# Mixture of experts: the second group of tiles is turned and routed within the first group's up products

**Profile.** The page is one execution under the profiler, slowest core; times in us unless marked ns, Lnnn a source line. Parts: engine busy times, 40 slices in busy tenths (PEclk is TensorE's granted clock), DMA queues, the critical chain, the costliest instruction groups (busy, mean ns, idle before and its releaser), DMA issues. The chain is left out here.

```text
span 2291.6 us, 37401 instructions
## 1 busy us (share of the span) xinstructions
PE 1991.9 (87%) x12497; PEld 1190.9 (52%) x12497; DVE 1390.1 (61%) x3145; ACT 1127.3 (49%) x2852; POOL 659.6 (29%) x938
## 2 busy tenths in 40 slices
PE   6779999879996888846999997887999999699997
PEld 3434455434443555634666665565666666244444
DVE  5468889644432655576666665554666665567752
ACT  4325555544431566332555553433666665267762
POOL 7444441100002441300111101723443332533312
PEclk8859999989997789877999999986999999599996
DMA  1043231096661331101000000001000000443321
GB/s 35 17 99 84 49 82 43 12 213 150 149 149 35 91 80 33 28 10 38 1 1 1 1 1 19 14 21 49 2 1 1 1 1 1 110 97 90 71 40 26
DMA packets 120575, 111.81 MB, mean 49 GB/s; under 512 B 55703, under 2 KB 93124, under 8 KB 118084
## 3 DMA queue, kind: packets, MB, share of 16 engines
q1 hardware_dynamic: 87108, 108.39, 20.1%
q10 hardware_dynamic: 33280, 1.05, 0.7%
HBM read 93.21 MB, written 15.20 MB: 47 GB/s over the span
## 5 line engine op out<-in xcount | busy, mean ns | idle before, releaser
L997 DVE TENSOR_REDUCE L_xattn_mx<-L_xattn_psS 128x1 f32<-128x512 f32 x512 | 326.4, 684 | 124.1 <-PE L_xattn_psS L1124 119.8
L1234 ACT ACTIVATE L_xattn_PT<-L_xattn_psT 128x512 f32<-128x512 f32 x512 | 283.7, 602 | 95.7 <-PE L_xattn_psT L1136 90.1
L627 ACT ACTIVATE L_attn_pr<-L_attn_psS,L_attn_negm 128x256 f32<-128x256 f32 (+1 forms) x512 | 222.9, 447 | 52.3 <-PE L_attn_psS L538 33.6
L1124 PE MATMUL L_xattn_psS<-L_xattn_KR,L_xattn_QR 72*128 72x512 bf16 x512 | 212.8, 421 | 37.4 <-DMA L_xattn_QR<-L_xattn_q_parts 21.2
L407 DVE TENSOR_REDUCE L_attn_negm<-L_attn_psS 128x2 f32<-128x512 f32 x256 | 165.0, 686 | 116.6 <-PE L_attn_psS L528 116.4
L1136 PE MATMUL L_xattn_psT<-L_xattn_QR,L_xattn_KR 75*128 75x256 bf16 x1024 | 198.1, 278 | 3.8 <-ACT L_xattn_PT L1234 1.8
L1150 PE MATMUL L_xattn_psO<-L_xattn_PT,L_xattn_V 128*32 128x256 f32 x2048 | 193.9, 401 | 3.1 <-ACT L_xattn_PT L1234 1.1
L2110 DVE TENSOR_TENSOR L_ffn_act<-L_ffn_act,L_ffn_cwb 128x512 f32<-128x512 f32 x128 | 86.7, 691 | 128.0 <-ACT L_ffn_act L2240 104.3
L528 PE MATMUL L_attn_psS<-L_attn_qk 64*128 64x256 f32 x1024 | 146.0, 403 | 9.0 <-ACT L_attn_pr L627 8.9
L2240 ACT ACTIVATE L_ffn_act<-L_ffn_psU 128x512 f32<-128x512 f32 (+1 forms) x132 | 78.6, 598 | 133.5 <-PE L_ffn_psU L2175 129.7
L2175 PE MATMUL L_ffn_psU<-L_ffn_hT,L_ffn_wup 128*128 128x512 f32 x256 | 131.6, 604 | 13.7 <-ACT L_ffn_act L2240 13.7
(11 more groups left out here) (560 smaller groups left out, 3942.5 us busy)
## 6 DMA issues: line engine op xcount, KB each, us to landing
L_ffn_cwb<-L_ffn_weights_by_expert SPq DMA_DIRECT2D x64, 512.0 KB, 13.3
L_xattn_KR<-L_xattn_k_parts SPq DMA_DIRECT2D x96, 192.0 KB
L_xattn_QR<-L_xattn_q_parts SPq DMA_DIRECT2D x32, 288.0 KB
L_xattn_k_parts<-L_xattn_ks SPq DMA_DIRECT2D x48, 128.0 KB, 2.4
L_xattn_ctxT<-in_ctx SPq DMA_DIRECT2D x24, 192.0 KB, 3.5
L_attn_QR<-L_attn_q_parts SPq DMA_DIRECT2D x16, 288.0 KB
L_attn_KR<-L_attn_k_parts SPq DMA_DIRECT2D x48, 96.0 KB
L_xattn_q_parts<-L_xattn_qs SPq DMA_DIRECT2D x48, 64.0 KB, 2.0
```

The lines of the kernel that those rows point to most:

```text
L627: ins = nc.scalar.activation(pr[n % 3][:, r, t, 0:width], psS[(2 * n + r) % 3][:, t, 0:width], ACT.Exp, bias=negm[:, n % 4, t, r:r + 1], a ...
L997: nc.vector.reduce_max(mx[:, b % 2, u, hd:hd + 1], psS[n % 2][:], AX.X).then_inc(s_used, 1)
L1124: ins = nc.tensor.matmul(psS[n % 2][:, i * keys:(i + 1) * keys], QR[b % NB][0:PAIR, hd, t * P:(t + 1) * P], KR[b % NB][0:PAIR, hd, :], sta ...
L1234: nc.scalar.activation(PT[n % NPT][:, 2 * u:2 * u + 2], psT[i % NPS][:], ACT.Exp).then_inc(exp_ready, 1)
```

**Timings so far.**

| what | before |
| --- | --- |
| device time, median of 3 runs | 2295.78 us (2288.3 to 2306.65) |
| the profiled execution's own time | 2293.35 us |
| its span in the trace | 2291.6 us |
| mean granted TensorE clock | 0.904 |
| TensorE (PE) busy | 1991.9 us, 87% |
| VectorE (DVE) busy | 1390.1 us, 61% |
| ScalarE (ACT) busy | 1127.3 us, 49% |
| broadcast weights `cwb` | 64 transfers of 512 KB, 13.3 us from issue to landing |

**Reference program.**

```python
shared = jax.nn.silu(xf @ Ws_up) @ Ws_down
aff = xf @ centroids.T
biased = aff + expert_biases
_, idx = jax.lax.top_k(biased, TOP_K)
sel = jnp.take_along_axis(aff, idx, axis=1)
w = jax.nn.sigmoid(sel)
w = w / (jnp.sum(w, axis=-1, keepdims=True) + 1e-08)
cw = jnp.zeros((T, E), dtype=x.dtype).at[jnp.arange(T)[:, None], idx].add(w)
h = jax.nn.silu(jnp.einsum('td,edf->etf', xf, W_up))
y = jnp.einsum('etf,efd->etd', h, W_down)
routed = jnp.einsum('etd,te->td', y, cw)
return (shared + routed).reshape(B, S, D)
```

**Change tried.** The routing of group 1 leaves the loop over steps. On VectorE `route_a(1)` and `route_b(1)` stand before the first `weigh`, where they stood at steps 16 and 20. On TensorE the rows of group 1 are turned at step 9 (before: 12), scored at 11 (14), and their weights turned at 18 (26); ScalarE copies the rows at 9 (13), takes the sigmoid at 12 (19), and copies the weights at 18 (27). The weights of group 0 are turned and copied at step 5 (10). Groups 2 and 3 keep their places.

```diff
--- before.py
+++ after.py
@@ -2122,14 +2122,16 @@
             route_b(0)
             find_moments(1)
             normalise(1)
+            route_a(1)
+            route_b(1)
             for n in range(N + LAG + 4):
                 g, j = n // STEPS, n % STEPS
                 if n < N and j >= 1:
                     weigh(n)
-                if g + 1 < NG:
-                    if j == 6 and g >= 1:
+                if 1 <= g < NG - 1:
+                    if j == 6:
                         find_moments(g + 1)
-                    if j == 8 and g >= 1:
+                    if j == 8:
                         normalise(g + 1)
                     if j == 16:
                         route_a(g + 1)
@@ -2202,9 +2204,13 @@
                 g, j = n // STEPS, n % STEPS
                 if n < N:
                     up(n)
-                if n == 10:
-                    turn_weights(0)
-                if g + 1 < NG:
+                if n in (5, 18):
+                    turn_weights(n // 18)
+                if n == 9:
+                    turn(1)
+                if n == 11:
+                    affinities(1)
+                if 1 <= g < NG - 1:
                     if j == 12:
                         turn(g + 1)
                     if j == 14:
@@ -2250,9 +2256,13 @@
                 g, j = n // STEPS, n % STEPS
                 if n < N:
                     silu(n)
-                if n == 10:
-                    copy_weights(0)
-                if g + 1 < NG:
+                if n in (5, 18):
+                    copy_weights(n // 18)
+                if n == 9:
+                    copy_h(1)
+                if n == 12:
+                    sigmoids(1)
+                if 1 <= g < NG - 1:
                     if j == 13:
                         copy_h(g + 1)
                     if j == 19:
```

**Outcome.** The kernel now needs 0.56% less time.

| what | before | after |
| --- | --- | --- |
| device time, median of 15 runs each | 2293.16 us (2284.0 to 2306.65) | 2280.45 us (2271.67 to 2285.69) |
| ratio of after to before, 95% interval | | 0.9944 [0.993, 0.9958] |
| the profiled execution's own time, its span | 2293.35, 2291.6 us | 2279.17, 2277.4 us |
| start of the layer's first statistics, of its last update of `x` | 453.09, 718.83 us | 449.79, 701.76 us |
| the layer, between these two starts | 265.74 us | 251.97 us |

The kernel is 12.7 us faster by the medians; the interval of the ratio gives 9.6 to 16.1 us. The two traces differ by 14.2 us: 3.30 us lie ahead of the layer, where the program is the same, 13.77 us in the layer, and the work behind it takes 2.87 us longer.

The account below looks back on a forecast made before the run. TensorE was taken to set the layer's pace, except in the first group of tiles. The terms -13.65 us idle, -2.4 us slow restart and +2.0 us sigmoid sum to -14.1 us; forecast 2281.5 us, range 2272 to 2291 us.

Parts of the forecast that it names:

- main cause: First group: ScalarE waits 13.62 us for scores VectorE copies behind sixteen weightings, so TensorE idles 13.65 us, which the change removes.
- slow restart: TensorE after the idle, from 504.26 us: busy 5.74 us of 500 to 510 us at clock 0.58, priced at 2.4 us.
- sigmoid at step 12: Two table loads and 0.42 us of work hold up products about 3.0 us, less roughly 1 us under two PSUM banks: 2.0 us.
- that hiding: Part of the sigmoid's 2.0 us falls within TensorE's existing 1.26 us wait for the first weighted pair; not taken in the sum.
- the earlier turn of the first weights: Group 0's weights turned earlier: helps little, 0 to 1 us, not taken in the sum.
- The reason given: For the 0 to 1 us of group 0's earlier weights: their store queues behind the expert matrices still loading.
- the way to a slower kernel: Late routing delays group 0's weighting; TensorE stands at step 18's weight turn; a 17 us wait would end at 2299 us.

**Why the prediction was right, and which terms it had wrong.**

The forecast was 2281.5 us, 14.3 us under the 2295.78 us then known for the kernel before, with a sum of terms of 14.1 us. Measured were 2280.45 us, 12.7 us (9.6 to 16.1 us) under a kernel before that took 2293.16 us in the median of 15 runs, and 13.77 us in the layer.

**The main cause, which the prediction had right.** TensorE stood 13.65 us in the first group because ScalarE, which works its list in order, waited at the second group's sigmoid for scores that VectorE copied only behind sixteen weightings, and these went at the pace of the broadcast transfers. With only the copy of those scores and the choice of the best eight put ahead of the weighting (and the normalising of group 2, where there was no wait before, moved earlier), the kernel took 2274.51 us, 0.9919 [0.9891, 0.9947] of before, and its layer fell from 265.74 to 250.55 us, with TensorE busy for 49.97 of the 50 us from 490 to 540 us. That layer adds up: 13.65 us of idle time and 2.00 us of slow restart (below) went, a wait for the first weighted pair grew by 0.41 us (1.67 instead of 1.26 us), together 15.24 us, and measured were 15.19 us. In the changed kernel TensorE is busy 30.00 of 30 us from 480 to 510 us, before 15.09.

**The slow restart, predicted at 2.4 us, was 2.0 us.** When the idle time was filled with products that nobody reads, the granted clock stayed at 1.00, and from the first up product after the wait to the layer's end took 212.57 instead of 214.57 us. The restart at the lower level, 1.2 GHz, was counted rightly as a cost of its own beside the idle time: these windows of the kernel before (length, busy time of PE, PEld, DVE, ACT, POOL, granted clock, DMA share, GB/s) show a granted clock of 0.51 for the first 4.14 us.

```profile
504.26:508.40 4.14, 4.14 (x5) 1.84 (x6) 3.97 (x10) 1.03 (x2) 0.00 (x0) 0.51 1.07 219
504.26:510.00 5.74, 5.74 (x9) 2.60 (x10) 5.51 (x13) 1.63 (x3) 0.00 (x0) 0.65 1.07 222
```

The 2.4 us were too much because the prediction took the mean clock of 500 to 510 us, 0.58, in which 4.26 us of idle time stand; over the busy 5.74 us the clock was 0.65, and (1 - 0.65) x 5.74 = 2.0 us.

**The sigmoid at step 12, predicted at 2.0 us, was 2.51 us of idle TensorE.** The two PSUM banks hid about 0.5 us of its 2.98 us, not 1 us. The 1.26 us that TensorE no longer waits for the first weighted pair come off, so the net is 1.25 us; the prediction named that hiding and left it out of the sum. At later steps, where down products stand between the up products, the same two table loads and sigmoid cost TensorE nothing: it was busy 5.39 of 5.42 us from 486.58 us in the kernel with only the scores ahead (sigmoid at step 19, 489.55 us), and 7.97 of 8 us from 502 us with the sigmoid at step 27 (505.27 us). That the down products are the reason is read from the order of work; it was not tested alone.

**A term that the prediction didn't have: the start of the layer.** From the first to the fifth SiLU the kernel before took 3.96 us and the changed one 5.17 us, as TensorE came to full clock later. The windows of that stretch, of before and of after (columns as above), with a granted clock of 0.90 and of 0.67:

```profile
463.18:467.14 3.96, 3.96 (x9) 1.25 (x9) 3.44 (x17) 2.38 (x4) 0.20 (x1) 0.90 1.29 236
459.86:465.03 5.17, 5.17 (x9) 1.80 (x9) 3.53 (x18) 2.38 (x5) 1.21 (x2) 0.67 1.27 247
```

The order of work up to there is the same in both, and the six other kernels, one trace each, lie at both ends (3.95 and 3.99 us, and 4.97 to 5.17 us). All three kernels with the whole routing ahead are among the long ones, but so are two that leave it in the loop. So these 1.2 us are taken as not the change's; what decides between the two was not shown. The Trainium skill, in "TensorE: Matmul & The Clock Gate", section "Part 1: The HAM clock gate (the "warmup" mystery)", says that how many matmuls run slowly at a start varies from run to run; the traces here agree, with 3.95 to 5.17 us for the same work in eight traces.

With these, the layer's difference of 13.77 us reads: 13.65 idle + 2.00 restart - 1.25 sigmoid - 1.21 start = 13.2 us. Of the 0.6 us that are left, 0.31 us are a wait of TensorE before the second group's scores (477.16 us in the trace of before) that is gone, and 0.3 us are not assigned. That the forecast's 14.1 us come so near is in part luck: its terms were off by 0.4, 0.75, 1.2 and 0.6 us, and these errors cancel in part.

**The step that failed: "the earlier turn of the first weights helps little, an estimate of 0 to 1 us".** Alone it is nearly so: with that turn moved and nothing else, the ratio was 1.0 [0.9978, 1.0021] and the layer 1.4 us shorter, a little over the estimate. The reason given was right as well: the store stands behind the expert matrices, 4.00 us until the next issue against 2.31 us. But in the traces it did more within the whole change. With the early routing and the turn left at step 10, the layer took 257.28 us, 5.3 us longer than with both, and TensorE stood 3.58 us at the turn of group 2's rows, which VectorE normalises behind the weighting of group 1. When that normalising was moved ahead as well, the wait was gone and the layer took 251.81 us, with the turn still at step 10. The prediction read the first wait behind the transfers and not the next one, which the first had hidden: before, TensorE came to that turn so late that the rows had been ready for 4.3 us (543.17 to 547.49 us).

```profile
542.06 1.11 DVE L2078 TENSOR_SCALAR L_ffn_h<-x,L_ffn_moments,L_ffn_rstd 128x128 f32<-128x128 f32 x4
...
547.49 0.60 PE L2147 MATMUL L_ffn_psM<-ident,L_ffn_h 128*128 128x128 f32 x4
```

That the changed kernel got past this wait, by 0.06 us in its trace, was not foreseen; this part of the hit is luck.

**What was named as the way to a slower kernel didn't come.** That was a late routing, which would hold up the weighting of group 0 and leave TensorE standing at the turn of group 1's weights. The routing ended at 478.01 us, 0.5 us ahead of the first weights, and the turn of the second weights at step 18 had no wait. Another place for it does bring such a wait: with the second half of the routing behind the weighting of step 28, TensorE stood 8.93 us at that turn and the kernel was at 0.9989 [0.9965, 1.0013] of before.

**What stays open.** The 5.3 us between early routing with and without the early turn are read from one trace each, and the intervals of the two ratios, [0.9928, 0.9976] and [0.993, 0.9958], overlap. In the changed kernel's trace the turn of group 2's rows came 0.06 us after they were ready; whether it waits there in other executions stays open. That the kernel with only the scores ahead is faster than the whole change isn't shown either: the intervals overlap, and 1.2 us of the 1.4 us between the layers are again the start.

**What to carry to other kernels.**

An engine whose list is paced by transfers makes everything behind that pace late: whatever other engines need from it, however short, should stand in its list ahead of the paced work, and it is enough to move the piece that is waited for. Here ScalarE waited for the copy of the scores alone, 0.42 us of work, and TensorE stood 13.65 us for it; what was moved by itself is that copy with the choice of the best eight, 2.46 us of work from 501.42 to 503.88 us. When such a wait is taken away, look at once for the next consumer of the same list, because the first wait may have been hiding it, and moving the wait to another engine's list earned nothing that the times show (0.9989 [0.9965, 1.0013]). A table switch on ScalarE cost less where TensorE had other work between the products that need ScalarE: nothing, against 2.51 us.

**What the runs showed of the hardware.**

- A 128 KB store on the queue that also carries the 512 KB broadcast loads took 2.31, 4.00 or 14.71 us until the next load was issued, by what stood ahead of it: little that was still under way, the last expert matrices, or four chunks of two such loads each.
- After an idle time of 13.65 us the first pair of float32 records took 2.08 us, and with the idle time filled 1.12 us; the granted clock was 0.51 over the first 4.14 us, and the whole restart cost 2.00 us.
- From the first to the fifth SiLU the same up products took 3.95 to 3.99 us in three of eight traces and 4.97 to 5.17 us in five, with the same order of work up to there; the granted clock of that stretch was 0.90 in the kernel before and 0.67 in the changed one.
- Two table loads of 1.28 us and a sigmoid of 0.42 us held ScalarE for 3.0 us from 474.46 us; TensorE stood 2.51 us for it in the changed kernel, and not at all where the sigmoid stood at step 19 or 27.
